# GpSimd takes over the joining of row maxima and the rounding of expert weights in a transformer block

### What is the reference?

```
def reference(x, w_qkv, w_out, router_w, w13, w2):      # x: 4 x 1024 x 128
    q, k, v = heads(x @ w_qkv)                          # 16 heads of 8
    x = layernorm(x + merge(softmax(q k^T / sqrt(8)) v) @ w_out)
    p = softmax(x @ router_w.T)                         # 8 experts, top 2, weights renormalised
    gate, up = split(x @ w13[e])                        # 128 -> 2 x 256, for each expert
    y = sum over the two taken e: weight_e * ((silu(gate) * up) @ w2[e])
    return layernorm(x + y)                             # all float32
```

### Which lines change?

The maxima of pairs 1 to 14 are joined by GpSimd, in four one-column instructions each, where VectorE joined them in one; pairs 0 and 15 stay with VectorE. VectorE transposes the joined maxima of these pairs after the first unit of the following pair, where it did so right behind the join. The high parts of the weights are copied by GpSimd ahead of the low parts, in pairs 2 to 9, and no longer by ScalarE. The root of the first variances is issued behind pair 13's join. The loads of experts 2 and 3 are asked for behind the shifts of pairs 1 and 2, where both were asked for behind that of pair 2.

```diff
--- before.py
+++ after.py
@@ -67,6 +67,7 @@
 IDLE_COLS = 256
 UNITS = 2 * GT
 LAG = 2
+WEIGHTS_BEHIND = 2
 PBUF = 4
 VCOLS = 32
 SQUARE = 32
@@ -380,9 +381,8 @@
                 if pg == 1:
                     for t in K_TERMS:
                         lay_k(sp, 1, t)
-                if pg == 2:
-                    for e in range(2, WBUF):
-                        load_expert(e)
+                if 1 <= pg < 1 + WBUF - 2:
+                    load_expert(pg + 1)
                 if pg == 4:
                     sp.dma_start(wout_sb[:, :], w_out).then_inc(weights_in, 16)
                     sp.dma_start(router_sb[:, :], router_t).then_inc(weights_in, 16)
@@ -420,7 +420,9 @@
                 pool.wait_ge(late_read, i + 1)
                 nc.gpsimd.tensor_tensor(parts_of(i, 1), late_x[:, i, :], parts_of(i, 0).bitcast(F32), ALU.subtract).then_inc(part_low, 1)
 
-            def low_weights(e):
+            def split_weights(e):
+                pool.wait_ge(experts_in[e], 2 * 16)
+                nc.gpsimd.tensor_copy(w13_hi[:, e, :], w13_in[:, e % WBUF, :]).then_inc(w_high, 1)
                 pool.wait_ge(w_high, e + 1)
                 nc.gpsimd.tensor_tensor(w13_lo[:, e, :], w13_in[:, e % WBUF, :], w13_hi[:, e, :].bitcast(F32), ALU.subtract).then_inc(w_split, 1)
 
@@ -436,9 +438,25 @@
 
             for i in range(LATE_PARTS):
                 low_part(i)
-            for e in range(NX):
-                low_weights(e)
-            root(0)
+            def join_on_pool(pg):
+
+                pool.wait_ge(max_done, (pg + 1) * UNITS)
+                if pg == 1:
+                    pool.wait_ge(row_max_cleared, 1)
+
+                need(pool, max_turned, pg - 1)
+                for t in range(GT):
+                    for head in range(2):
+                        last = nc.gpsimd.tensor_scalar(row_max[:, pg % 2, t, head:head + 1], maxima[:, pg % 2, 0, head, t:t + 1],
+                                                       maxima[:, pg % 2, 1, head, t:t + 1], None, ALU.max)
+                last.then_inc(row_max_ready, 1)
+
+            for pg in range(1, PGS - 1):
+                join_on_pool(pg)
+                if WEIGHTS_BEHIND <= pg < WEIGHTS_BEHIND + NX:
+                    split_weights(pg - WEIGHTS_BEHIND)
+                if pg == PGS - 3:
+                    root(0)
             low_tokens(0)
             root(1)
             low_tokens(1)
@@ -762,10 +780,6 @@
                     nc.scalar.copy(parts_of(j, 0), late_bank(j)[:, :]).then_inc(part_high, 1)
                     nc.scalar.copy(late_x[:, j, :], late_bank(j)[:, :]).then_inc(late_read, 1)
 
-            def high_weights(e):
-                act.wait_ge(experts_in[e], 2 * 16)
-                nc.scalar.copy(w13_hi[:, e, :], w13_in[:, e % WBUF, :]).then_inc(w_high, 1)
-
             def exponentiate_head(n, head):
                 nc.scalar.activation(probs[:, n % PBUF, head * KT:(head + 1) * KT].rearrange("p h t -> p (h t)"), score_bank(n, head),
                                      ACT.Exp, scale=SCALE).then_inc(exp_done, 1)
@@ -823,8 +837,6 @@
                     for t in K_TERMS:
                         if K_PART[t] == 1:
                             lay_k(act, 0, t)
-                if n % 4 == 0 and 0 < n // 4 <= NX:
-                    high_weights(n // 4 - 1)
                 if n == 3:
                     act.wait_ge(ident_ready, 1)
                     nc.scalar.copy(ident_r[:, :], ident[:, :]).then_inc(ident_rounded, 1)
@@ -869,6 +881,8 @@
             def find_max(m):
                 pg, v = divmod(m, UNITS)
                 half, tile = divmod(v, GT)
+                if v == 0:
+                    need(dve, row_max_ready, pg - 1)
                 dve.wait_ge(keys_scored, m + 1)
                 nc.vector.tensor_reduce(maxima[:, pg % 2, half, :, tile], wide[max_buffer("maxima", m)][:, :].rearrange("p (h k) -> p h k", h=2),
                                         AX_X, ALU.max).then_inc(max_done, 1)
@@ -1005,9 +1019,13 @@
                         lay_first(2)
                     if m == UNITS - 1:
                         dve.wait_ge(row_max_cleared, 1)
-                    if m % UNITS == UNITS - 1:
-                        join_max(m // UNITS)
-                        turn_max(m // UNITS)
+                        join_max(0)
+                        turn_max(0)
+                    if m % UNITS == 0 and m > UNITS:
+                        turn_max(m // UNITS - 1)
+                    if m == ENTRIES - 1:
+                        join_max(PGS - 1)
+                        turn_max(PGS - 1)
                 if n in TURN_AT:
                     normalize(TURN_AT[n])
                 if n == AT_PROJECT:
```

### Where does the old version spend its time?

How to read it: one execution, slowest core, us unless ns; L and a number is a source line. 1 busy time by engine, 2 the same in 40 slices (tenths; PEclk the granted TensorE clock), 3 DMA queues, 4 the chain that set the end, 5 groups by cost and what they waited for, 6 DMA issues and landing times.

```text
span 148.6 us, 4467 instructions; the slowest of 8 cores (147.4 to 148.6 us)
## 1 busy us (share of the span) xinstructions
PE 132.5 (89%) x1832; PEld 96.2 (65%) x1832; DVE 119.0 (80%) x239; ACT 97.9 (66%) x186; POOL 25.5 (17%) x35
## 2 busy tenths in 40 slices
PE   7978999889889888988899998998999999999950
PEld 5313665555455555555565655686899999999940
DVE  5079989999999999999999999760377876566872
ACT  3345449999998999989789869989434651231100
POOL 7914500320330233030000100010010100001000
PEclk9999999999999999999999999999999999999997
DMA  4661438444351400000000000000000000000101
GB/s 93 168 145 48 105 117 180 119 132 110 86 177 46 111 1 1 4 1 5 0 5 3 5 0 5 0 5 4 0 2 4 0 0 0 0 4 0 35 2 35
DMA packets 6211, 6.54 MB, mean 44 GB/s; under 512 B 1648, under 2 KB 4208, under 8 KB 6192
## 3 DMA queue, kind: packets, MB, share of 16 engines
q1 hardware_dynamic: 5360, 5.74, 14.6%
q10 hardware_dynamic: 832, 0.53, 1.6%
HBM read 4.20 MB, written 0.26 MB: 30 GB/s over the span
## 4 chain that ended last, share of the span: by engine, by line
PE 46%; ACT 19%; DVE 18%; issue 15%; POOLq 0%; POOL 0%; DVEq 0%; ACTq 0%
ACT probs L770 15%; DVE maxima L873 13%; PE psO L663 5%; PE psO L536 5%; PE wide L518 5%; PE wide L621 5%; PE wide L622 4%; PE wide L623 4%; PE psO L453 4%; PE wide L491 4%; PE psM L518 3%; ACT w_hi L767 2%; PE psO L459 1%; ACT oT_sb L779 1%; PE wide L580 1%
## 5 line engine op out<-in xcount | busy, mean ns | idle before, releaser
L873 DVE TENSOR_REDUCE maxima<-wide 128x2 f32<-128x1024 f32 x64 | 74.9, 1209 | 1.6 <-PE wide L491 1.2
L770 ACT ACTIVATE probs<-wide 128x512 f32<-128x512 f32 x74 | 42.9, 603 | 5.8 <-PE psM L518 3.5
L536 PE MATMUL psO<-probs,VX 128*32 128x128 f32 x1024 | 40.2, 278 | 0.9 <-ACT oT_sb L779 0.5
L518 PE MATMUL wide<-QX,KX 32*128 32x256 f32 x180 | 30.9, 323 | 4.1 <-ACT probs L770 2.2
L491 PE MATMUL wide<-KX,QX 32*128 32x512 f32 x128 | 31.9, 497 | 1.6 <-DVE KX L862 1.4
L536 PEld LDWEIGHTS psO<-probs,VX 128*32 128x32 f32 x1024 | 24.4, 109 | 10.7 <-ACT probs L770 3.9
L518 PEld LDWEIGHTS wide<-QX,KX 32*128 32x128 f32 x180 | 18.6, 183 | 13.8 <-ACT probs L770 12.3
L770 ACT ACTIVATE probs<-psM 128x512 f32<-128x512 f32 x38 | 22.9, 603 | 2.9 <-PE wide L518 2.2
L842 ACT ACTIVATE silu_sb<-wide 128x512 f32<-128x512 f32 x16 | 9.6, 599 | 18.6 <-PE wide L623 18.5
L518 PE MATMUL psM<-QX,KX 32*128 32x256 f32 x76 | 18.9, 328 | 2.6 <-ACT probs L770 1.6
L621 PE MATMUL wide<-x1T_hi,w_hi 128*128 128x256 f32 x64 | 19.7, 308 | 0.0
(11 more groups left out here) (120 smaller groups left out, 139.3 us busy)
## 6 DMA issues: line engine op xcount, KB each, us to landing
w_in<-w SPq DMA_DIRECT2D x8, 256.0 KB, 3.2
w_sb<-w SPq DMA_DIRECT2D x8, 128.0 KB, 3.3
KX<-k_parts SPq DMA_DIRECT2D x3, 256.0 KB, 3.7
xT_sb<-xT SPq DMA_DIRECT2D x2, 256.0 KB, 3.0
QX<-turned_max SPq DMA_DIRECT2D x32, 1.0 KB
KX<-k_parts ACTq DMA_DIRECT2D x3, 128.0 KB, 2.6
QX<-q_parts SPq DMA_DIRECT2D x3, 128.0 KB, 2.7
xres_sb<-xres SPq DMA_DIRECT2D x1, 256.0 KB, 3.5
```

The costliest lines, as they stand in the source:

```text
L518: last = nc.tensor.matmul(score_bank(n, head)[:, k * G:(k + 1) * G], KX[rows, at, keys], QX[rows, at, g * G:(g + 1) * G], start=True, stop ...
L536: last = nc.tensor.matmul(psO[at:at + VCOLS, pg % 2 * P:(pg % 2 + 1) * P], VX[:, j * KT + k, 2 * pair + head, :], probs[:, n % PBUF, head ...
L770: nc.scalar.activation(probs[:, n % PBUF, head * KT:(head + 1) * KT].rearrange("p h t -> p (h t)"), score_bank(n, head), ACT.Exp, scale=SC ...
L873: nc.vector.tensor_reduce(maxima[:, pg % 2, half, :, tile], wide[max_buffer("maxima", m)][:, :].rearrange("p (h k) -> p h k", h=2), AX_X, ...
```

### What were the times without the change?

| what | value |
| --- | --- |
| median of 3 runs | 150.89 us |
| profiled execution: its time, its span on the slowest core | 150.76 us, 148.6 us |
| busy over the span: TensorE, VectorE, ScalarE, GpSimd | 132.5, 119.0, 97.9, 25.5 us |
| ScalarE, high part of one expert's weights (L767), x8 | 622 ns each |
| GpSimd, low part of one expert's weights (L425), x8 | 1275 ns each |
| GpSimd, root of two variances (L431, 128 x 2), x4 | 695 ns each |
| GpSimd, setting a column of 128 x 1 (L414), x8 | 102 ns each |
| granted TensorE clock, 20 to 130 us | 1.00 |

### What did the forecast say?

VectorE and ScalarE, both nearly full, were taken to bound the attention loop at about 5.08 us a pair; 0.08 to 0.2 us less over about fourteen pairs saves 1.1 to 2.8 us, giving 149.4 us, range 147.8 to 151.3.

### Faster or slower?

The kernel now needs 2.0% more time.

The changed kernel takes 153.69 us (median of 4 runs, 153.32 to 154.29) against 150.85 us for the kernel before (also four): 1.0195 of it, with a 95% interval from 1.017 to 1.022. It is slower by about 2.8 us. The profiled execution took 154.29 us.

The account below looks back on a forecast made before the run.

Parts of the forecast that it names:

- a pair shrinks by 0.08 to 0.2 us: Attention loop: with the join off VectorE and copies off ScalarE, about fourteen pairs save 1.1 to 2.8 us in all.
- GpSimd has room for the work: Attention loop: GpSimd gets at most some 2.5 us more work per pair, which fits into its idle time.
- the shift still lands in time: Attention loop, transpose a unit later: landing, products with V and next scores take 3.3 us, covered by VectorE's 3.5 us.
- The way to the other side that I named: GpSimd's four instructions outlast the 1.17 us unit; each pair grows 0.2 us, ending about 153.5 us; slower overall: 0.21.

### Why was the prediction wrong?

The forecast was 149.4 us in a range from 147.8 to 151.3; the kernel took 153.69 us, 1.0195 of the time before.

**The main cause.** The shift rows (the row maxima that two small DMAs bring into QX) reach TensorE too late at some pairs, because the maxima are transposed a unit later in a loop that has become shorter. In the profiled execution TensorE idled for them 1.2 to 1.6 us at pair 2 and 1.0 to 1.3 us at pair 12 on every core, and during or just behind such waits its granted clock halved on six of eight cores. About 1.9 of the 2.8 us lost came with that idling and its half clock. Three measurements show it. With TensorE's wait moved behind its products with V, 0.6 us later, and all else as changed, the kernel took 149.82 us. With these waits and those of pairs 3 and 4 filled by products of zeros, so that the shift was as late but TensorE wasn't idle, no clock fell and it took 151.59 us, 1.0068 of the time before. With join and transpose back on VectorE and in time, it took 150.76 us. The first two keep all of GpSimd's added work, so that work isn't the cause.

**That a pair shrinks by 0.08 to 0.2 us: right on the whole, though unevenly.** In quiet pairs of mid loop the time from transpose to transpose went from 5.08 to 4.79 us, more than forecast. From the transpose of pair 5 to that of pair 12, a stretch without a long wait, the slowest core took 36.29 us, and 37.27 in the kernel before: 0.14 us for each of seven pairs. In the quiet pairs taking the join off VectorE gave the larger part: with the copies moved but the join left on VectorE, a pair took 4.98 us and the kernel 150.67 to 150.76 us, no measurable gain.

**That GpSimd has room for the work: right, but only just.** Its four instructions started 0.10 us behind VectorE's last reduction of the pair, took 1.03 us and ended 0.03 us ahead of the transpose: 1.16 us together, where the unit that hides them takes 1.17. In three or four pairs of each core (6, 7, 10 and mostly 14) they were what the transpose waited for, and it came up to 0.13 us later than right behind a reduction. A fifth such instruction, at 0.26 us by these four, would not fit (an estimate).

**That the shift still lands in time, "with a few tenths to spare": the step that failed.** I took the landing from one quiet pair of the kernel before (DMA traffic ended 2.1 us behind the transpose) and set it and TensorE's next work, 3.3 us, against VectorE's transpose and three reductions (3.5 us are the reductions alone; with the transpose's 0.16 it is 3.7). In quiet pairs that held: the products that wait for the shift started 2.33 to 2.37 us behind the transpose, TensorE's weight loads waited 0.2 to 0.35 us for it, and VectorE's reductions ran on. At pair 2 it was 3.6 us on the slowest core, with the queue still busy with 1.24 and 1.23 us issues of expert 2's loads; at pair 12 it was 3.34 us, where an 8 KB fetch of instructions met the shift (below). A margin read in one pair was applied to fourteen. In the kernel before, the products that wait for the shift of the transpose at 56.88 us stood 3.48 us behind it:

```profile
60.36 0.65 PE L536 MATMUL psO<-probs,VX 128*32 128x128 f32 x16
```

That is about one unit, 1.17 us, more than a quiet landing needs, and it hid nearly all late landings there.

**What the sum lacked: the clock.** I priced a late shift as its own waiting time. During or just behind the long waits the clock fell to half, the lower of its two levels, for some 3 to 7 us at a time on six of the eight cores. Of the 2.8 us lost, about 1.9 us went when the idling alone was taken out. The granted clock in the rows is 1.00 or 0.50, with values between them only in windows that hold a change. The Trainium skill, on the page "TensorE: Matmul & The Clock Gate", section "What's actually happening", says that the gate has these two levels and that activity releases it; this trace agrees. On core 5 TensorE was busy for 3.00 of the 3.00 us from 31 us on, at 0.50, before its clock came back.

**The way to the other side that I named was the wrong one, though its time, 153.5 us, came close.** GpSimd's join was not longer than the unit that hides it, and it held the transpose up by some 0.1 us in a few pairs, not by 0.2 us in each. The shift was late for another reason, and most of the loss came from the clock: that the two times agree is luck.

**The delay isn't the cause by itself, either.** With join and transpose both on VectorE a unit later, and the old pace of 5.07 us a pair, the kernel took 151.07 us, 0.3% more than before, and in one of ten executions 152.69. That kernel differs from the changed one in more than its longer pair: expert 2's loads don't stand ahead of the shift of pair 2, and no 8 KB fetch met the shift of pair 12, where the products waited 0.2 to 0.3 us. What each of the three adds wasn't separated, except that with the loads alone put back the changed kernel took 151.99 us, with the long wait now at pair 3.

Open: why waits of one length halve the clock on one core and not on another (core 4 waited 1.55 us at pair 2 and kept it, core 5 waited 1.20 us and lost it). It isn't the core: in another execution of the same kernel core 4 was the slowest, at 151.9 us and a mean clock of 0.959.

### What carries over to other kernels?

When work moves to a spare engine a step later, look for what waits at the end of its result's path, here a DMA and then TensorE, and read that margin where the path is slowest, not in one quiet pair: issue queue, other loads, fetches of instructions, every core. A loop that gets faster shortens the time in which a latency hides, so gain and margin must be taken from the same sum. If TensorE must wait, put the wait as late as the data allow: here two lines turned 2% slower into 0.5% faster.

### What did the runs show of the hardware that was not expected?

- Single waits of 1.0 to 1.6 us between TensorE's products came with falls of the granted clock to half on some cores; with the same stretches filled by products of zeros no core's clock fell. With the loads asked for as before, one core waited 1.90 us and lost the clock as well.
- An issue of an expert's load took 1.24 us on the queue at pair 2 and 0.43 to 0.47 us in quiet stretches; the shift behind it was issued 1.10 us after its transpose began, where 0.27 us are usual.
- At pair 12 of the changed kernel the shift was about 1 us later than in mid loop, on all cores. The DMA traffic of that stretch, windows of the slowest core after:

```profile
83.00:83.20 0.20, 0.00 (x1) 0.00 (x0) 0.20 (x1) 0.17 (x1) 0.00 (x0) 1.00 0.10 41
...
83.40:83.60 0.20, 0.00 (x0) 0.00 (x0) 0.20 (x2) 0.20 (x2) 0.00 (x0) 1.00 0.31 82
```

82 GB/s over 0.2 us are 16 KB and 41 GB/s are 8 KB, where both DMAs of a shift move 2 KB. The profile has two queues of kind "instruction": one with 14 packets for 0.23 MB, 16 KB each, one with 5 for 0.04 MB, 8 KB each. So these are fetches of instructions that the shift met, and the packets recorded in the trace tell which go with the delay. Of the 96 shifts of pairs 3 to 14 on the eight cores, 20 had an 8 KB packet on the way between 1.0 and 2.5 us behind their transpose (pair 12 on every core); their last semaphore update came 2.65 to 3.44 us behind it. The other 76, some beside a 16 KB packet, landed at 2.28 to 2.37 us. In the kernel before the shifts of pairs 3 and 5 met such 8 KB packets and landed at 2.59 to 3.84 us, which the unit more of room hid, but for the one wait of 0.33 us. No run moved these packets alone, so that they cause the delay is read from the traces and not shown by a change. The Trainium skill, on the page "Runtime: NRT & Kernel Launch", section "Instruction fetch mechanics", says that an engine's instructions are refilled in blocks of 16 KiB through a DMA queue of its own; the packets of the first queue agree, the 8 KB of the second differ.
